# A transformer tower on one core: the beginning rebuilt, stages cut in pieces with steps of their own, the maxima's parts formed from PSUM, and the feed-forward's second product in 32-column tiles

## The chip, the core and the metric

The kernel runs on one core of one Trainium2 chip. The metric is the device time in microseconds. Engines: TensorE (PE; PEld is its weight load), VectorE (DVE), ScalarE (ACT), GpSimd (POOL) and SyncE (SP, which here only issues transfers).

## The reference

Four batches of 512 tokens with 256 features pass softmax attention with 16 heads, get a class token in front, then a decayed linear recurrence with 8 heads and a group norm, then a low-rank feed-forward, each of the last two behind a layer norm and with a residual.

```python
qkv = einsum('bysd,ed->byse', x, w_qkv) + b_qkv            # 16 heads of 16
attn = softmax(einsum('bhqd,bhkd->bhqk', q, k) / 4)
h = einsum('bse,oe->bso', attn @ v, w_out) + b_out
h = concatenate([cls_tok, h], axis=1)
# step t: S = g * S + k_t[:, None] * v_t[None, :];  y_t = S^T q_t
out = group_norm(y) * gn_weight + gn_bias
h = h + out @ Wo.T
P = layer_norm(h) @ U1                                     # 256 -> 64
H = gelu(P @ V1 + b1)                                      # 64 -> 1024
h = h + (H @ U2) @ V2 + b2                                 # 1024 -> 64 -> 256
```

## The kernel before

The softmax attention is a loop of 256 steps, 64 for each batch: 16 heads by 4 tiles. At step s TensorE makes two products. `mx_ps` is the score tile for the maxima of step s + 23 (`AHEAD`), which VectorE reduces over its rows (`negmax`, L1125). `st_ps` is the transposed score tile of step s, with the negated maximum as two extra rows of the operand; ScalarE takes its exponential (L835). Each of the two has two banks. Every fourth step the exponentials are multiplied with the values (`pv_ps`, four products in 32-column tiles). Queries and keys are split in three bf16 parts (`split`), which SyncE copies into the operands `qr` and `kr` by 12 transfers for each half of the heads. FQ, FK and FV (0 and 1) are the projections; for batch 0 they read x and the weights in float32, for later batches they are three products of high and low parts (`x_parts`, `weight_parts`).

Sixteen maxima make a group. VectorE splits them in two bf16 parts (`mparts`), stage MT transposes these on TensorE, VectorE copies them out (`mrows`, L903), and two transfers put them in the two rows of `qr`, for the group's score products.

The rest of the work is cut in stages, each a product on TensorE with a copy on VectorE or ScalarE, one batch behind the loop. VT to OP0 and OP1 is the output projection, LA and LB the layer norms; HT, RQ, RK, RV, KT, KV, SS, A and Y are the recurrence; GM, GV and GZ its norm, and WO its projection; HU, U1, H0 to H7 (with GELUs on ScalarE), Q0 to Q7 and V0, V1 the feed-forward. C stages are the class token's. NR divides by the row sums. Stages share three PSUM banks (`ps`); at the end they have eight.

The order on every engine comes from tables of step numbers: `AT` for each stage, `AT_FIRST` for batch 1's projections, `END` for what follows the last step. All engines walk the same list: in step s first the loop's own work, then the stages of the step. `banks()` gives each product its bank, and semaphores `full` and `drained` for each bank carry the waits. The queues are in order on each engine, so an instruction that waits holds all that stand behind it. `walk` has steps from -64; the opening is its negative part, in which batch 0 is projected, split and copied, and the first 23 maxima are taken.

```python
for it, t, step, todo in walk:      # VectorE
    m = step + AHEAD
    ...                             # reduce maximum m, split the group's parts
    for name, b in todo:
        stage(name, b)
```

## Time and profile before

| | us |
|---|---|
| median of 3 runs | 493.76 (493.13 to 498.9) |
| the profiled execution | 491.25 |
| its span, first to last instruction | 489.4 |

The profile shows one execution. Its span is 1.85 us under that execution's own time. Rows of it are in the section below; a busy share is an average over the opening, the loop and the end. A matmul's own time overlaps with its successor's, so the distance of starts says what one costs TensorE. One float32 matmul is two records.

### The profile page before, as it was taken

The numbers are of one execution on the slowest core, as the hardware profiler recorded it, in microseconds if no ns is written. First come the engines' busy times: TensorE is split into PE (matmuls) and PEld (weight loads), VectorE is DVE, ScalarE is ACT, GpSimd is POOL, SyncE is SP. The second block draws the span as 40 slices with busy tenths as digits, with TensorE's granted clock in tenths as the row PEclk, the third lists the DMA queues.
The fourth block names the chain that finished last, engine by engine and source line by source line (L and its number), as shares of the span: only waits on it lengthen the run. The fifth ranks groups of instructions, "written<-read, shape, count | busy, mean of one in ns | idle before, by whom it ended". The sixth has DMA issues, their size and how long they took to land.

```text
span 489.4 us, 7429 instructions
## 1 busy us (share of the span) xinstructions
PE 427.8 (87%) x2686; PEld 227.8 (47%) x2686; DVE 328.4 (67%) x705; ACT 247.4 (51%) x435; POOL 92.5 (19%) x91
## 2 busy tenths in 40 slices
PE   4588999998998988898998969898998887995787
PEld 2333333225666553335666533334565423584464
DVE  2978776887656799177657799188768842636572
ACT  2337667675662445666663436664453566410242
POOL 6427016104410022004510021001000020100130
PEclk9969999999998989999999999999999999999699
DMA  3665104033000310025000310033000000000011
GB/s 123 185 115 199 68 3 129 2 91 82 2 1 3 81 49 3 0 89 127 1 2 3 84 47 1 0 91 83 3 1 2 2 1 0 1 1 1 1 44 45
DMA packets 18380, 21.61 MB, mean 44 GB/s; under 512 B 2844, under 2 KB 17320, under 8 KB 18088
## 3 DMA queue, kind: packets, MB, share of 16 engines
q1 hardware_dynamic: 18344, 21.13, 15.2%
q8 instruction: 22, 0.36, 0.3%
q14 instruction: 14, 0.11, 0.1%
HBM read 6.31 MB, written 2.10 MB: 17 GB/s over the span
## 4 chain that ended last, share of the span: by engine, by line
PE 59%; DVE 29%; issue 5%; ACT 4%; DMA 1%; POOL 1%; SPq 0%; DVEq 0%; ACTq 0%; POOLq 0%
PE ps L442 26%; PE mx_ps L442 12%; DVE negmax L1125 10%; PE pv_ps L442 9%; PE st_ps L442 9%; DVE bst L871 2%; PE ps L478 1%; DVE qkf L988 1%; DMA hn<-xt 1%; DVE hn L971 1%; DVE h L1045 1%; PE ps L513 1%; ACT probs L835 1%; DVE h L923 1%; DVE mv L875 1%
## 5 line engine op out<-in xcount | busy, mean ns | idle before, releaser
L835 ACT ACTIVATE probs<-st_ps 128x512 f32<-128x512 f32 x256 | 145.8, 598 | 108.5 <-PE st_ps L442 107.0
L1125 DVE TENSOR_REDUCE negmax<-mx_ps 128x1 f32<-128x512 f32 x256 | 165.2, 682 | 49.2 <-PE mx_ps L442 48.1
L442 PE MATMUL mx_ps<-kr,qr 96*128 96x512 bf16 x256 | 101.2, 398 | 20.6 <-DVE negmax L1125 14.6
L442 PE MATMUL st_ps<-qr,kr 98*128 98x512 bf16 x256 | 97.3, 384 | 2.8 <-ACT probs L835 1.9
L442 PEld LDWEIGHTS mx_ps<-kr,qr 96*128 96x128 bf16 x256 | 24.7, 98 | 97.8 <-DVE negmax L1125 69.2
L442 PE MATMUL pv_ps<-probs,vaug 128*32 128x512 f32 x512 | 69.1, 612 | 0.0
L442 PEld LDWEIGHTS st_ps<-qr,kr 98*128 98x128 bf16 x256 | 24.8, 98 | 19.1 <-ACT probs L835 11.5
L1213 POOL TENSOR_TENSOR grs<-gvar,mhalf 128x2 f32<-128x2 f32 x4 | 2.8, 689 | 133.9 <-DVE gvar L1025 133.9
L1184 POOL TENSOR_TENSOR vaug<-vstage,fpack 128x512 f32<-128x512 f32 x8 | 10.7, 1332 | 83.2 <-PE pv_ps L442 83.2
L442 PE MATMUL ps<-hid 32*128 32x128 f32 (+1 forms) x228 | 18.7, 284 | 4.2 <-DVE qkf L988 4.2
L442 PEld LDWEIGHTS pv_ps<-probs,vaug 128*32 128x32 f32 x512 | 10.1, 108 | 25.7 <-issue 23.3
L1159 POOL TENSOR_TENSOR rstd<-rstd,mhalf 128x2 f32<-128x2 f32 x16 | 11.4, 713 | 56.0 <-DVE rstd L878 56.0
L442 PEld LDWEIGHTS ps<-hid 32*128 32x128 f32 (+1 forms) x228 | 16.4, 188 | 11.1 <-DVE qkf L988 6.4
L807 ACT ACTIVATE hid<-ps,rpack 128x512 f32<-128x512 f32 x19 | 12.2, 686 | 16.1 <-PE ps L442 16.1
L948 DVE TENSOR_TENSOR hid<-ps,rpack 128x512 f32<-128x512 f32 x12 | 8.3, 692 | 15.6 <-PE ps L442 15.6
L1199 POOL TENSOR_TENSOR qkf<-qkf,split 128x512 f32<-128x512 f32 x12 | 13.9, 1160 | 23.0 <-ACT qkf L748 23.0
L1205 POOL TENSOR_TENSOR split<-qkf,split 128x512 bf16<-128x512 f32 x12 | 13.9, 1161 | 20.5 <-ACT split L753 20.2
L442 PE MATMUL ps<-weights_high,z_high 128*128 128x256 f32 x56 | 12.6, 309 | 5.9 <-ACT z_high L784 5.7
L1167 POOL TENSOR_TENSOR weights_low<-hid,weights_high 128x512 fp32r<-128x512 f32 (+2 forms) x10 | 13.7, 1388 | 16.3 <-ACT weights_high L829 16.2
L940 DVE TENSOR_TENSOR hT_low<-ps,hT_high 128x512 fp32r<-128x512 f32 x12 | 7.7, 680 | 11.1 <-ACT hT_high L773 11.1
L746 ACT ACTIVATE split<-ps,hbias 128x512 bf16<-128x512 f32 x12 | 8.2, 688 | 13.6 <-PE ps L442 13.4
L442 PE MATMUL ps<-hn,hid 128*128 128x512 f32 x16 | 9.0, 727 | 6.1 <-DMA hn<-xt 6.1
(294 smaller groups left out, 747.0 us busy)
## 6 DMA issues: line engine op xcount, KB each, us to landing
qr<-split SPq DMA_DIRECT2D x48, 128.0 KB, 2.5
kr<-split SPq DMA_DIRECT2D x48, 128.0 KB, 2.4
hn<-xt SPq DMA_DIRECT2D x4, 512.0 KB, 4.1
hid<-weights SPq DMA_DIRECT2D x1, 1920.0 KB, 10.7
out_dram<-hn SPq DMA_DIRECT2D x6, 256.0 KB
rpack<-rest SPq DMA_DIRECT2D x1, 1223.0 KB, 5.4
hid<-front_weights SPq DMA_DIRECT2D x1, 512.0 KB, 3.9
qr<-mrows SPq DMA_DIRECT2D x32, 4.0 KB, 1.7
```

The lines of the kernel that those rows point to most:

```text
L442: return nc.tensor.matmul(o, a, b, start=start, stop=stop, skip_group_check=check)
L746: nc.scalar.activation(split[:, i, 0, half, :], bank(key)[:, :], ACT.Identity, bias=hbias[:, i, half:half + 1], scale=0.5).then_inc(first_ ...
L807: inc_drained(nc.scalar.activation(tails[b].hid[:, f, :], bank(key)[:, :], ACT.Gelu_apprx_tanh, bias=w("b1")[:, f:f + 1]), key)
L835: nc.scalar.activation(probs[:, kt % 2, j, :], st_ps[:, step % 2, :], ACT.Exp).then_inc(exp_done, 1)
L871: nc.vector.bn_stats(bst[:, q, :], tails[b].h[:, q, :]).then_inc(v_chain, 1)
L948: inc_drained(nc.vector.tensor_tensor(dst[:, ft, :].rearrange("p (a n) -> p a n", a=QT), bank(key)[:, :].rearrange("p (a n) -> p a n", a=Q ...
L1125: nc.vector.tensor_reduce(negmax[:, n % 2, m % GS:m % GS + 1], mx_ps[:, m % 2, :], AX, ALU.max, negate=True).then_inc(max_done, 1)
L1159: nc.gpsimd.tensor_tensor(rstd[:, at], rstd[:, at], mhalf[:, at], ALU.pow).then_inc(ln_rstd, 1)
L1167: nc.gpsimd.tensor_tensor(low, whole(name), high, ALU.subtract).then_inc(w_low, 1)
L1184: nc.gpsimd.tensor_tensor(vaug[:, :, heads, 0:HD], vstage[:, :, features].rearrange("p q (h d) -> p q h d", d=HD), bias, ALU.add)\
L1199: nc.gpsimd.tensor_tensor(qkf[:, i, :], qkf[:, i, :], split[:, i, 0, half, :], ALU.subtract).then_inc(qk_rest, 1)
L1205: nc.gpsimd.tensor_tensor(split[:, i, 2, half, :], qkf[:, i, :], split[:, i, 1, half, :], ALU.subtract).then_inc(qk_parts, 1)
```

## The change

- Opening: wq, wk and wv are loaded apart, x behind wq; batch 1's x goes to `h` rather than `hn`, at once. TensorE runs nine products of no use first (`WARM`) and eight more behind the projections (`WARM_AGAIN`). ScalarE forms the first bf16 part from PSUM, and a transfer starts when its part is there. VectorE makes two of the low weight parts and half of the fill of `kr`; GpSimd's copies of batch 1's x wait for the last split. The projections of batch 1 all run before step 0.
- Stages in pieces: a stage's table entry may be a tuple of steps, and its matmuls are dealt out to them (`Piece`, `mine`). All steps are new, the last iteration has a table of its own, and `END` is new.
- `VECTOR_BEHIND` and `SCALAR_BEHIND` name stages whose copy comes in the next step, behind that step's loop work. `VALUES_BEHIND` puts `pv_ps` behind the stages in two steps of 16.
- Maxima: MT transposes the float32 maxima themselves, and VectorE forms both parts from PSUM (L1035, L1036), where two instructions before MT and one behind it did so.
- Q: each of the 64-column products is two of 32 columns.

```diff
-    "FQ0": 7, "FK0": 11, "FQ1": 14, "FK1": 14, "FV0": 28, "FV1": 28, "VT": 5, "OP0": 8, "OP1": 8, "HT": 12,
...
-    "HU": 45, "U1": 48, "H0": 53, "H1": 53, "H2": 53, "Q0": 53, "Q1": 53, "H3": 53, "H4": 53, "Q2": 53, "Q3": 53,
...
+    "Q6": 52, "Q7": 52, "FK0": (11, 12), "VT": 6, "FK1": 21, "FV0": (37, 38), "FQ0": (8, 10, 11), "FV1": 42,
+    "RK0": 19, "OP0": 8, "OP1": 10, "FQ1": (14, 15, 16), "RQ0": 15, "RQ1": (18, 20), "HT": 13, "RV0": (16, 19, 20),
...
+AT_OPEN = {
+    "FQ0": 3, "FK0": 5, "FQ1": 6, "FK1": 7, "FV0": 8, "FV1": 8, "SQ0": 5, "SK0": 6, "SQ1": 7, "SK1": 9, "XS": 4,
+}
 AT_FIRST = {
-    "FQ0": -13, "FK0": -11, "FQ1": -6, "FK1": -5, "FV0": 19, "FV1": 24, "SQ0": -8, "SK0": -7, "SQ1": -3, "SK1": -3,
-    "XS": -19,
+    "FQ0": (-20, -19), "FK0": (-17, -17, -16), "FQ1": (-14, -13, -11), "FK1": -9, "FV0": (-4, -3, -3),
+    "FV1": (-4, -3, -2, -1), "SQ0": -14, "SK0": -12, "SQ1": -5, "SK1": -2,
 }
 END_FIRST = 4
...
+AT_LAST = {
+    "VT": 6, "HT": 12, "OP0": 8, "RK0": 16, "OP1": 8, "RQ1": 16, "RQ0": (13, 13, 16), "RK1": (14, 14, 15),
...
+VECTOR_BEHIND = ("A01", "A10", "FK0", "FQ1", "FV1", "H2", "H4", "H5", "H6", "H7", "HU0", "HU1", "KT0", "KV1", "Q1", "Q5", "RK1", "RV0", "SK0", "SQ1", "SS", "V1", "WO0", "XS")
+SCALAR_BEHIND = ("A02", "A03", "A10", "A11", "A12", "KV0", "KV1", "LB", "OP0", "Q0", "Q3", "Q4", "Q5", "Q7", "RK0", "RK1", "SK0", "SQ0", "SS")
+VALUES_FIRST, VALUES_BEHIND = (), (6, 10)
...
-REP, REP_FIRST = [32, 0], [-44, -40]
-V_COPY, V_COPY_FIRST = [40, 1], [-25, -3]
+REP = [30, 0]
+V_COPY = [44, 0]
+V_COPY_FIRST = [-40, -39]
 REST_LOAD, CLASS_NORM = 5, 25
-W_SPLIT = [-40, -40, -39, 30, 33, 34, 37, 38, 39, 40]
-X_LOAD, X_LOAD_FIRST = 61, -42
-
-
-def stages(it):
+W_SPLIT = [-62, -62, -57, 30, 30, 37, 37, 38, 38, 42]
+X_LOAD = 63
+WARM, WARM_AGAIN = 9, 8
+Piece = namedtuple("Piece", "at of")
+WHOLE = Piece(0, 1)
...
+        def walk_behind(names):
+            out, held = [], []
+            for it, t, step, todo in walk:
+                behind = [] if it == B else [entry for entry in todo if entry[0] in names]
+                out.append((it, t, step, held + [entry for entry in todo if entry not in behind]))
+                held = behind
+            return out
...
-            first = woff["wk"].stop
-            sp.dma_start(staged[0][:, 0:first], front_weights[:, 0:first]).then_inc(front_in, 16)
+            sp.dma_start(whole("wq"), front_weights[:, woff["wq"]]).then_inc(wq_in, 16)
             sp.dma_start(xT, xt[0]).then_inc(x_in, 16)
+            sp.dma_start(whole("wk"), front_weights[:, woff["wk"]]).then_inc(wk_in, 16)
             sp.dma_start(fpack[:, :], front).then_inc(small_in, 16)
-            sp.dma_start(staged[0][:, first:], front_weights[:, first:]).then_inc(wv_in, 16)
+            sp.dma_start(whole("wv"), front_weights[:, woff["wv"]]).then_inc(wv_in, 16)
+            sp.dma_start(x_next, xt[1]).then_inc(x_next_in, 16)
+            for half in range(2):
+                for i, part in (0, 0), (1, 0), (0, 1), (0, 2), (1, 1), (1, 2):
+                    n = 2 * half + i + 1
+                    sp.wait_ge((first_part, first_second, qk_parts)[part], n)
+                    for g in range(PARTS):
+                        if (Q_PART, K_PART)[i][g] == part:
+                            sp.dma_start((qr, kr)[i][g:KR:PARTS, HH * half:HH * (half + 1), :],
+                                         split[:, i, part, half, :]).then_inc(rep[half], 16)
             for it, t, step, todo in walk:
                 for half in range(2):
                     b = it + 1 - half
-                    if step == REP_FIRST[half]:
-                        b = 0
...
-                    pe.wait_ge(m_split, b + 1)
-                    pe.wait_ge(consts, 3)
-                    inc_full(nc.tensor.transpose(o[:, 0:P // 2].bitcast(BF16)[0:2 * GS, :],
-                                                 mparts[:, :, :].rearrange("p a b -> p (a b)"), identb[:, :]), key)
+                    pe.wait_ge(max_done, GS * (b + 1))
+                    pe.wait_ge(small_in, 16)
+                    inc_full(mm(o[0:GS, 0:P], negmax[:, b % 2, :], ident, True, True), key)
...
-                    i = f % 2
-                    last = mm(o[RANK * i:RANK * (i + 1), :], u2[:, f, :], tails[b].hid[:, f, :], f < 2, f >= FT - 2, True)
+                    for r in range(0, RANK, 32):
+                        at = RANK * (f % 2) + r
+                        last = mm(o[at:at + 32, :], u2[:, f, r:r + 32], tails[b].hid[:, f, :], f < 2, f >= FT - 2, True)
...
+            pe.wait_ge(warm_set, 1)
+            for _ in range(WARM):
+                mm(mx_ps[:, 0, :], split[:, 0, 2, 0, 0:P], split[:, 0, 2, 0, :], True, True)
+            for it, t, step, todo in walk_pieces:
+                if step % GS in VALUES_FIRST:
+                    values(step)
+                m = step + AHEAD
+                if m == -2:
+                    pe.wait_ge(first_part, 1)
+                    for _ in range(WARM_AGAIN):
+                        mm(mx_ps[:, 0, :], split[:, 0, 0, 0, 0:P], split[:, 0, 0, 0, :], True, True)
...
+            def weight_low(i):
+                dve.wait_ge(w_high, i + 1)
+                high, low = (part[:, woff[WEIGHTS[i][0]]] for part in weight_parts)
+                nc.vector.tensor_tensor(low, whole(WEIGHTS[i][0]), high, ALU.subtract).then_inc(w_low, 1)
+            nc.vector.memset(split[:, 0, 2, 0, :], 0.0).then_inc(warm_set, 1)
+            nc.vector.memset(kr[KR:KM, HH:NH, :], 1.0).then_inc(ones_done, 1)
+            weight_low(0)
...
-                    vlink(nc.vector.tensor_copy(split[:, i, 0, half, :], qkf[:, i, :]))
+                    dve.wait_ge(first_part, 2 * half + i + 1)
                     vlink(nc.vector.tensor_tensor(qkf[:, i, :], qkf[:, i, :], split[:, i, 0, half, :], ALU.subtract))
-                    vlink(nc.vector.tensor_copy(split[:, i, 1, half, :], qkf[:, i, :]))
+                    nc.vector.tensor_copy(split[:, i, 1, half, :], qkf[:, i, :]).then_inc(first_second, 1)
+                    dve.wait_ge(first_second, 2 * half + i + 1)
...
+                    rows = bank(key)[0:GS, 0:P]
+                    vlink(nc.vector.tensor_copy(mrows[:, 0, :], rows))
+                    inc_drained(nc.vector.tensor_tensor(mrows[:, 1, :], rows, mrows[:, 0, :], ALU.subtract), key)
...
-                    if m % GS == GS - 1:
-
-                        dve.wait_ge(max_done, m + 1)
-                        if n:
-                            wait_full(dve, ("MT", n - 1))
-                        vlink(nc.vector.tensor_copy(mparts[:, 0, :], negmax[:, n % 2, :]))
-                        nc.vector.tensor_tensor(mparts[:, 1, :], negmax[:, n % 2, :], mparts[:, 0, :],
-                                                ALU.subtract).then_inc(m_split, 1)
...
-            nc.gpsimd.memset(kr[KR:KM, :, :], 1.0).then_inc(ones_done, 1)
-            pool.wait_ge(ones_done, 1)
             nc.gpsimd.memset(mhalf[:, :], -0.5).then_inc(halves_set, 1)
+            pool.wait_ge(halves_set, 1)
             nc.gpsimd.memset(one[:, :], 1.0).then_inc(halves_set, 1)
+            pool.wait_ge(halves_set, 2)
+            nc.gpsimd.memset(kr[KR:KM, 0:HH, :], 1.0).then_inc(zeros_done, 1)
+            pool.wait_ge(zeros_done, 1)
```

SyncE at the start, before. `staged` (hid) holds the weights, `fpack` the biases.

```order
1 L378 DMA hid<-front_weights 128x1024
2 L379 DMA hn<-xt 128x1024
3 L380 DMA fpack<-front 128x388
4 L381 DMA hid<-front_weights 128x512
5 L395 DMA qr<-split 16x8x512 [waits qk_parts]
6 L395 DMA qr<-split 16x8x512 x5
7 L395 DMA kr<-split 16x8x512 [waits qk_parts]
8 L395 DMA kr<-split 16x8x512 x5
```

After: ahead of these waits stand six loads instead of four.

```order
1 L434 DMA hid<-front_weights 128x512
2 L435 DMA hn<-xt 128x1024
3 L436 DMA hid<-front_weights 128x512
4 L437 DMA fpack<-front 128x388
5 L438 DMA hid<-front_weights 128x512
6 L439 DMA h<-xt 128x1024
7 L447 DMA qr<-split 16x8x512 [waits first_part]
8 L447 DMA qr<-split 16x8x512 x2
9 L447 DMA kr<-split 16x8x512 [waits first_part]
10 L447 DMA kr<-split 16x8x512 x2
11 L447 DMA qr<-split 16x8x512 [waits first_second]
12 L447 DMA qr<-split 16x8x512
```

The first transfer of `split` waited for all three parts and now waits for the first alone, and the order is by part.

TensorE at the feed-forward of batch 0, before: `p_parts` products are H, `hid` products are Q.

```order
539 L442 MATMUL ps<-p_parts,weights_high 128x512 [waits drained0]
540 L442 MATMUL ps<-p_parts,weights_low 128x512
541 L442 MATMUL ps<-p_parts,weights_high 128x512 [waits drained1]
542 L442 MATMUL ps<-p_parts,weights_low 128x512
543 L442 MATMUL ps<-hid,rpack 64x512 [waits drained2]
544 L442 MATMUL ps<-hid,rpack 64x512 [waits drained0]
545 L442 MATMUL ps<-p_parts,weights_high 128x512 [waits drained0]
546 L442 MATMUL ps<-p_parts,weights_low 128x512
547 L442 MATMUL ps<-p_parts,weights_high 128x512 [waits drained1]
548 L442 MATMUL ps<-p_parts,weights_low 128x512
549 L442 MATMUL ps<-hid,rpack 64x512 [waits drained1]
550 L442 MATMUL ps<-hid,rpack 64x512 [waits drained0]
```

After, the same place, from H7 on.

```order
563 L504 MATMUL ps<-p_parts,weights_high 128x512 [waits drained1]
564 L504 MATMUL ps<-p_parts,weights_low 128x512
565 L504 MATMUL mx_ps<-kr,qr 128x512 [waits max_done]
566 L504 MATMUL st_ps<-qr,kr 128x512 [waits exp_done]
567 L504 MATMUL ps<-hid,rpack 32x512 [waits drained2,drained0]
568 L504 MATMUL ps<-hid,rpack 32x512
569 L504 MATMUL ps<-hid,rpack 32x512 [waits drained1]
570 L504 MATMUL ps<-hid,rpack 32x512
571 L504 MATMUL ps<-hid,rpack 32x512 [waits drained0]
572 L504 MATMUL ps<-hid,rpack 32x512
573 L504 MATMUL ps<-hid,rpack 32x512 [waits drained2]
574 L504 MATMUL ps<-hid,rpack 32x512
```

H and Q alternated in pairs within one step; now all eight H stand in step 50 and the Q behind them, in two halves each.

TensorE from batch 0's value projections to batch 1's, before.

```order
5 L442 MATMUL ps<-hid,hn 128x256 [waits wv_in,drained1]
6 L442 MATMUL ps<-hid,hn 128x256 x3
7 L442 MATMUL ps<-hid,hn 128x256 [waits wv_in,drained2]
8 L442 MATMUL ps<-hid,hn 128x256 x3
9 L442 MATMUL mx_ps<-kr,qr 128x512 [waits rep0]
10 L442 MATMUL mx_ps<-kr,qr 128x512
11 L442 MATMUL mx_ps<-kr,qr 128x512 [waits max_done] x9
12 L442 MATMUL ps<-x_high,weights_high 128x512 [waits x_low,drained0]
13 L442 MATMUL ps<-x_high,weights_high 128x512
14 L442 MATMUL ps<-x_high,weights_low 128x512 x2
```

After.

```order
9 L504 MATMUL ps<-hid,hn 128x256 [waits wv_in,drained1]
10 L504 MATMUL ps<-hid,hn 128x256 x3
11 L504 MATMUL ps<-hid,hn 128x256 [waits wv_in,drained2]
12 L504 MATMUL ps<-hid,hn 128x256 x3
13 L504 MATMUL mx_ps<-split 128x512 [waits first_part]
14 L504 MATMUL mx_ps<-split 128x512 x7
15 L504 MATMUL mx_ps<-kr,qr 128x512 [waits rep0]
16 L504 MATMUL mx_ps<-kr,qr 128x512
17 L504 MATMUL mx_ps<-kr,qr 128x512 [waits max_done] x2
18 L504 MATMUL ps<-x_high,weights_high 128x512 [waits w_low,x_low,drained0]
19 L504 MATMUL ps<-x_high,weights_high 128x512
20 L504 MATMUL ps<-x_high,weights_low 128x512
```

Eight products of no use stand ahead of the first maxima, and FQ0 of batch 1 begins after four maxima instead of eleven, with a maximum within it.

## Rows read from the trace of the kernel before

**Rows 1.** The page's part 1: busy us, share of the span, instructions of each engine.
```profile
PE 427.8 (87%) x2686; PEld 227.8 (47%) x2686; DVE 328.4 (67%) x705; ACT 247.4 (51%) x435; POOL 92.5 (19%) x91
```

**Rows 2.** Table of stretches: bounds in us, length, busy us (instructions) by engine, clock, DMA share, GB/s.
```profile
0.00:44.00 44.00, 29.82 (x82) 14.50 (x82) 29.67 (x45) 14.47 (x23) 23.75 (x22) 0.88 0.48 125
44.00:106.40 62.40, 59.44 (x318) 20.03 (x316) 48.14 (x93) 42.60 (x78) 14.58 (x12) 0.97 0.24 82
106.40:217.40 111.00, 102.55 (x656) 57.31 (x656) 76.34 (x167) 62.20 (x111) 20.18 (x20) 0.97 0.13 35
217.40:326.80 109.40, 99.75 (x657) 54.66 (x657) 76.32 (x167) 62.21 (x111) 20.20 (x20) 1.00 0.15 40
326.80:413.00 86.20, 75.66 (x541) 39.48 (x542) 58.53 (x136) 45.10 (x83) 7.18 (x9) 1.00 0.07 20
413.00:489.40 76.40, 60.54 (x436) 41.84 (x434) 39.37 (x101) 20.77 (x35) 6.57 (x9) 0.93 0.05 15
```

**Rows 3.** Timeline of the opening: start us, us, engine, line, what, count, idle time before.
```profile
6.14 9.01 PE L442 MATMUL ps<-hn,hid 128*128 128x512 f32 x16 [6.14 <-DMA hn<-xt]
...
9.93 0.69 ACT L748 ACTIVATE qkf<-ps,hbias 128x512 f32<-128x512 f32 x1 [0.80 <-PE ps L442]
...
13.02 3.89 SPq L395 DMA_DIRECT2D qr<-split  x6
...
16.80 1.64 DVE L897 TENSOR_TENSOR split<-qkf,split 128x512 bf16<-128x512 f32 x1
...
22.67 0.60 PE L442 MATMUL mx_ps<-kr,qr 96*128 96x512 bf16 x2 [4.06 <-DMA kr<-split]
...
23.56 7.65 DVE L1125 TENSOR_REDUCE negmax<-mx_ps 128x1 f32<-128x512 f32 x11
...
40.40 1.20 SPq L416 DMA_DIRECT2D qr<-mrows  x2
...
43.90 0.38 PE L442 MATMUL st_ps<-qr,kr 98*128 98x512 bf16 x1
```

**Rows 4.** The chain that ended last, merged: start us, us, engine, tile and line, count.
```profile
30.48 2.56 PE ps L442 x6
...
40.09 1.36 PE ps L442 x6
...
59.37 1.42 PE ps L442 x12
```

**Rows 5.** Timeline: the maxima's two parts on VectorE, at 50 us and at 85 us.
```profile
50.54 0.17 DVE L1132 CAST mparts<-negmax 128x16 bf16<-128x16 f32 x1
...
85.38 0.85 DVE L1132 CAST mparts<-negmax 128x16 bf16<-128x16 f32 x1
...
86.27 1.21 DVE L1133 TENSOR_TENSOR mparts<-negmax,mparts 128x16 bf16<-128x16 f32 x1
```

**Rows 6.** Timeline of TensorE and, last, ScalarE at the feed-forward of batch 0.
```profile
195.96 0.59 PE L442 MATMUL ps<-p_parts,weights_high 128*128 128x512 f32 x1
...
199.10 1.56 PE L442 MATMUL ps<-hid,rpack 128*64 128x512 f32 x4 [1.38 <-ACT hid L807]
...
201.72 1.45 PE L442 MATMUL ps<-hid,rpack 128*64 128x512 f32 x4
...
206.72 1.07 PE L442 MATMUL pv_ps<-probs,vaug 128*32 128x512 f32 x8
207.72 1.08 PE L442 MATMUL ps<-hid,rpack 128*64 128x512 f32 x4
...
198.26 1.84 ACT L807 ACTIVATE hid<-ps,rpack 128x512 f32<-128x512 f32 x3
```

**Rows 7.** Timeline of TensorE at A02 and at WO0, batch 0.
```profile
152.58 0.68 PE L442 MATMUL ps<-hid 32*128 32x128 f32 x7 [1.39 <-DVE qkf L988]
...
177.07 0.62 PE L442 MATMUL ps<-weights_high,z_high 128*128 128x256 f32 x2 [1.91 <-ACT z_high L784]
```

**Rows 8.** Timeline of TensorE behind the maxima's transpose at 120 us.
```profile
121.83 0.39 PE L442 MATMUL mx_ps<-kr,qr 96*128 96x512 bf16 x1 [1.21 <-DVE negmax L1125]
```

More of the change, by code:

```diff
@@ L442, in mm, with product @@
                 return nc.tensor.matmul(o, a, b, start=start, stop=stop, skip_group_check=check)
-            def product(o, a, b, left, right, low_ready=None, order=((0, 0), (0, 1), (1, 0))):
+            def product(o, a, b, left, right, mine, low_ready=None, order=((0, 0), (0, 1), (1, 0)), before=0, of=1):
                 pairs = [(a[i], b[j]) for i, j in order] if isinstance(a, list) else [(a, b)]
+                last = None
                 for n, (x, y) in enumerate(pairs):
-                    if n == len(pairs) - 1 and low_ready:
-                        low_ready()
@@ L452, in product @@
                     for k in range(KC):
-                        last = mm(o, x[:, k, left], y[:, k, right], n + k == 0, n + k == len(pairs) + KC - 2)
-                return last
-            def tokens_out(key, lhs, weights, i, low_ready=None):
+                        if mine(before + n * KC + k, of * KC * len(pairs)):
+                            if n == len(pairs) - 1 and k == 0 and low_ready:
+                                low_ready()
+                            last = mm(o, x[:, k, left], y[:, k, right], n + k == 0, n + k == len(pairs) + KC - 2)
```

306 lines of the change are left out of this document (188 added, 118 removed), and 12 rows, old and new, of tables (AT, AT_LAST).

## The prediction

> **What bounds the kernel now.** I read the page first, then the table of stretches, then the timelines of the places that the change touches. The page says that TensorE is busy for 87% of the span, VectorE for 67% and ScalarE for 51%, which by itself names no bound [rows 1]. The table of stretches then splits the 489.4 us into three parts with different limits [rows 2]. The opening, up to 44 us, has TensorE busy for 29.8 us at a clock of 0.88; a chain of copies and transfers sets it. The loop, 44 to 413 us, has TensorE busy for 337 us of 369 (its four rows added), or 91%: there it is nearly the bound, and what is left are its own waits. The end, 413 to 489.4 us, is a chain of small products and copies with 16 us of idle TensorE [rows 2]. An edit therefore pays where it shortens the opening chain or removes a TensorE wait; it pays nothing on ScalarE and GpSimd in the loop.
>
> **The opening.** Before, x lands at 6.0 and the first product starts at 6.14. The first maxima product runs at 22.67, and the first score product (st_ps, whose exponentials start the loop) at 43.90 [rows 3]. Between them the chain is: four projections; VectorE's four-step splits, the last stretched to 1.64 us; 12 transfers issued by SyncE at 0.65 us each (six took 3.89); 16 maxima; the parts, the transpose and two row transfers (issued at 40.40, used at 43.90, so 3.5 us) [rows 3].
> - Loads: wq and x are now 768 KB ahead of the first product where 1024 KB were. At the pace at which those came in (1 MB in some 4 us before 6.0) x lands 0.8 us earlier, at about 5.2.
> - Clock: nine dummy products run on TensorE from about 1 us. Six matmuls took 2.56 us at the low level early on and 1.36 us at the high one [rows 4], so they halve. FQ0, whose copy starts at 9.93 [rows 3], takes 1.7 us instead of 3.5. FQ0 then ends at about 7.0 and FV1 near 16, against 18.6.
> - Splits: ScalarE now forms the first part, straight from PSUM, and the transfers start part by part. I expect the first transfer near 8.0. ScalarE then waits for batch 1's x (near 9.2) and copies it twice, so FK0's first part ends near 11.0. Nine transfers come behind it: 11.1 + 9 x 0.65 = 16.9, and with the landing the first maxima product at about 18.8, or 3.9 us earlier. VectorE finishes its splits near 17.0, since nothing of GpSimd's reads beside them, and no longer delays the first maximum.
> - Maxima: before, 11 took 7.65 us, 0.695 each [rows 3], while FQ0 of batch 1 held TensorE for 2.56 us between them [rows 4]. From 19.4 us, 16 of them at 0.695 end at 30.5, plus 1 us for pieces of FQ0 to FK1 between them: 31.5, against 37.5 before. Two more maxima and the two-part copy from PSUM (0.4 us) give 33.4, and the 3.5 us of rows gives the first score product at about 36.9.
> That is **-7.0 us**. Bounds: -3 (the clock falls back before the maxima, see the rivals, and x is no earlier) to -9 (batch 1's x lands early enough not to hold FK0).
>
> **The loop, first 64 steps.** FV0 and FV1 of batch 1 leave steps 19 and 24 for steps -4 to -1, where VectorE's maxima are the limit and hide them. Their 12 matmuls took 1.42 us each time (FV0 in [rows 4]): **-2.8**; if the cover is gone, 0. The maxima's parts: VectorE's pair took 0.85 and 1.21 us beside GpSimd's weight copies at 85.38, against 0.38 us at 50.54 [rows 5]. The new pair reads PSUM and I take 0.4 us at any time: **-1.6** (0 to -2.5).
> The Trainium skill, SBUF — State Buffer, Who interferes with whom, states that a VectorE instruction with at most one SBUF input, outside the two-port modes, does not contend with GpSimd. By it the new pair is never stretched and the term is -1.6; were it stretched as the old one, the term would be 0. The old pair, whose inputs are in SBUF, is the one that is stretched [rows 5].
>
> **The loop, the feed-forward.** Before, H0 to H7 and Q0 to Q5 run in step 53 as pairs that wait for one another: H0 at 195.96, Q0 only at 199.10 after a wait of 1.38 us for the GELU, then Q pairs of 1.45 us; where a pair had nothing to wait for it took 1.08 [rows 6]. From H0 to the end of Q7, without the step's other products, it is 11.2 us for 7.7 us of work. After, all eight H stand in one row and are paced by the GELUs: the first starts 2.3 us behind H0, three take 1.84 us [rows 6], so H7 runs near 5.8 us, and eight Q follow without a wait in 4.0 us: 9.8. That is -1.4, twice: **-2.8** (0 to -6, if ScalarE has loaded its table earlier).
> The 32-column tiles themselves: four matmul passes of two 64-column products took 1.08 us, and eight passes of four 32-column ones 1.07 (pv_ps) [rows 6]. Two 64-column products already run side by side, so I take **0** (+0.5 for 64 more instructions to -0.8 for switches of width).
>
> **The loop, other waits.** Three places return in each of three iterations. WO0 waits for z_high, 1.91 us [rows 7]; GM and GV come a step earlier, and a step is 111 / 64 = 1.7 us, so I take -1.3 each, **-4**. A02 waits 1.39 us for a bank, which VectorE frees with A00's mask (qkf) and only behind the state update SS [rows 7]; A00 now stands ahead of SS on VectorE, which is loaded there: -1 each, **-3**. After a maxima transpose mx_ps waits for VectorE, 1.21 us [rows 8], and so in five places, at 120, 183, 231, 292 and 340 us, that I put at 0.9 to 1.9 each; VectorE now takes many stage copies one maximum later (VECTOR_BEHIND), and I take half of 6.9 us: **-3.4**. The end has the same waits once, and H and Q moved into others: **-2** (+1 to -5).
>
> **What is given back.** The loop's terms sum to -17.6. VectorE is busy for 76.3 us of 111 in the second iteration [rows 2], all in blocks, so some closed waits reappear in front of the next maximum. I give a third back, +5.9. No row gives this share; its ends are 0 and all.
>
> **Sum.** -7.0 - 17.6 - 2.0 + 5.9 = -20.7 us. The profiled execution took 491.25, 1.85 more than its span; less 20.7 that is 470.5. The median of the runs shown is 493.76, 0.5% above it, so the forecast is **472** for the median.
>
> **Rivals.**
> - The opening comes, the loop doesn't: each wait of TensorE is replaced by one on VectorE. For it speaks that maxima set the pace wherever TensorE has little to do (0.695 us for each, [rows 3]); against it, that VectorE idles for a third of each iteration. -7 - 2.8 - 1.6 = -11.4: 482. Chance 0.2.
> - The whole sum, nothing given back, and feed-forward and end at their favourable ends: -35: 458. Chance 0.12.
> - The dummies don't hold the clock. TensorE has about 1 us of idle time between the second eight dummies and the first maxima product, and maxima alone fill a third of its time; in the trace before it stayed at the low level from 22.7 to beyond 30 us through products of that kind [rows 4]. The four projections of batch 1 would take 2.56 us each and the maxima wait for them: +4 us on the forecast, 476. The Trainium skill, TensorE: Matmul & The Clock Gate, HAM oscillation, says that waits between bursts of products send the clock back to its lower level each time; by it this rival happens. Chance 0.13.
> - Slower: the banks run short. Three PSUM banks serve all stages, and a stage in pieces holds its bank for up to three steps, some 5 us. Eleven stages of an iteration are in pieces. If each makes the next product wait, in 33 places, it turns the gain into a loss from 20.7 / 33 = 0.63 us each; at 1 us it is +33 - 21: 506. For it: A02's wait of 1.39 us is already one for a bank [rows 7]. Against it: it is the one such place of an iteration that I found, and WO0's and mx_ps's are for data [rows 7, 8]. Chance 0.05.
> - The change does nothing measurable, its moves being neutral: 491 to 494. Chance 0.03.
> The forecast has the remaining 0.47.
>
> **Range and chances.** 459 to 485 takes in the forecast, the clock rival, the first rival and the edge of the favourable one. A measurement of this kernel can tell about 2%, so faster means under 483.9: the forecast, the clock rival, the favourable one and two thirds of the first, 0.85. Within 2%: 0.10. Slower: 0.05.
>
> **What would show it.** In the changed trace: the first product near 5.2 us with the clock at its high level, the first maxima product near 18.8, the first score product near 37; FQ0 of batch 1 in 1.4 us and not 2.6 if the clock rival is wrong; the L1035 and L1036 pair at 0.4 us everywhere; H0 to Q7 in under 10 us; WO0's wait below 1 us. I am wrong in kind if the opening is not shorter, or if the loop shows new waits of TensorE for free banks; wrong in size if the waits of mx_ps for VectorE grow by more than 6 us.

## The result, and the profile after

The changed kernel takes 457.24 us (median of 4 runs, 456.11 to 459.52), the kernel before in the same job 496.33 (493.13 to 504.08). The ratio is 0.924, with a 95% interval of 0.915 to 0.932; it leaves out the execution of 504.08 us, which fell in the slower state. The forecast was 472 us with a range of 459 to 485. The direction was right; the size was not, and the time lies below the range: the span fell from 489.4 to 455.8 us, by 33.6, where the sum of the prediction was 20.7.

The page's part 1 of the changed kernel answers to [rows 1]: TensorE is busy for 93% of the span where it was for 87%.

```profile
PE 422.1 (93%) x2783; PEld 225.4 (49%) x2783; DVE 324.6 (71%) x688; ACT 249.4 (55%) x440; POOL 86.8 (19%) x89
```

Where the time went is told by the table of stretches of the changed kernel, cut at the same points of the program as [rows 2]: the first score product, then every 64 steps, 3.6 us behind the start of the last score product, and the end. Its columns are those of [rows 2].

```profile
0.00:35.50 35.50, 32.27 (x123) 17.70 (x124) 26.96 (x43) 18.20 (x31) 19.68 (x22) 1.00 0.50 148
35.50:94.20 58.70, 56.81 (x298) 17.43 (x296) 46.16 (x89) 41.66 (x75) 12.04 (x10) 0.97 0.26 91
94.20:197.00 102.80, 99.27 (x676) 54.58 (x676) 76.67 (x164) 61.80 (x110) 20.55 (x20) 1.00 0.15 42
197.00:300.00 103.00, 99.27 (x676) 54.56 (x677) 76.73 (x164) 61.94 (x111) 20.69 (x20) 1.00 0.14 37
300.00:383.50 83.50, 76.34 (x552) 40.12 (x553) 58.85 (x133) 46.35 (x85) 7.25 (x9) 1.00 0.08 20
383.50:455.80 72.30, 58.19 (x460) 41.00 (x458) 39.23 (x101) 19.40 (x34) 6.58 (x9) 0.98 0.05 16
```

Subtracted row by row from [rows 2], the stretches give -8.5 (opening), -3.7, -8.2, -6.4, -2.7 and -4.1 us. The four in the middle are the loop: -21.0. There TensorE's idle time (length less busy) went from 31.6 to 16.3 us, and its busy time from 337.4 to 331.7. So 15 us of the loop's gain are waits that are gone, and nearly 6 are time in which the same products ran faster or stood elsewhere. In the two full iterations alone the waits that have a named releaser fell from 8.1 and 9.3 us to 3.1 in each. TensorE's wait for maxima is part of that: in the whole loop it fell from 10.8 to 5.0 us, in the opening from 4.0 to 1.7.

The second view cuts the two full iterations into quarters of 16 steps. Here is the kernel before, quarters two to four of its first iteration and two and three of its second; the columns are as above.

```profile
133.70:165.90 32.20, 30.82 (x252) 20.47 (x251) 20.62 (x43) 14.12 (x27) 2.32 (x2) 0.95 0.02 4
165.90:190.60 24.70, 21.19 (x147) 11.30 (x145) 22.49 (x58) 12.26 (x22) 5.73 (x7) 0.93 0.24 63
190.60:217.40 26.80, 24.95 (x116) 10.11 (x114) 13.89 (x26) 17.54 (x29) 0.00 (x0) 1.00 0.06 20
...
244.90:275.60 30.70, 29.31 (x252) 19.26 (x251) 20.63 (x43) 14.10 (x27) 2.32 (x2) 1.00 0.02 4
275.60:300.00 24.40, 19.88 (x146) 9.84 (x145) 22.39 (x58) 12.26 (x22) 5.74 (x7) 1.00 0.24 63
```

Quarters two to four of the first iteration in the changed kernel:

```profile
117.40:147.80 30.40, 29.60 (x243) 19.09 (x242) 21.52 (x42) 15.89 (x30) 5.82 (x5) 1.00 0.01 2
147.80:171.70 23.90, 22.66 (x171) 13.06 (x171) 21.68 (x56) 13.41 (x26) 5.74 (x7) 1.00 0.26 68
171.70:197.00 25.30, 23.88 (x132) 9.23 (x130) 14.33 (x26) 17.46 (x29) 0.00 (x0) 1.00 0.12 40
```

The third quarter is the one to look at. It had 3.5 us of idle TensorE (24.70 less 21.19), 4.5 in the second iteration, and has 1.2 now, though it holds 24 more matmuls: FV0 and FV1 of the next batch, which the table moved from step 28 to 37, 38 and 42. FK1 and RQ1 went from the first quarter to the second.

The columns "0.95" and "0.93" of the first iteration before are the second thing to see. Cut in stretches of 3 us, the kernel before shows where they come from (TensorE only: length, busy us, records, granted clock):

```profile
153.00:156.00 3.00, 3.00 (x22) 0.56 0.05 11
...
177.00:180.00 3.00, 2.93 (x14) 0.54 0.00 0
...
264.00:267.00 3.00, 3.00 (x33) 1.00 0.02 3
...
288.00:291.00 3.00, 3.00 (x26) 1.00 0.03 5
```

Behind A02's wait (152.58) and WO0's (177.07, both in [rows 7]) the clock went to its low level. One iteration later it did not, behind waits of the same kind. The first iteration took 111.0 us and the second 109.4 [rows 2]: by this comparison the two falls cost 1.6 us. In the changed kernel both full iterations have a clock of 1.00 and are within 0.2 us of one length.

The places that the prediction named, in the changed kernel. On top the opening (all engines), then A02's wait and that of a later A stage, WO0's first wait, and the feed-forward on TensorE; the columns are those of [rows 3]:

```profile
5.22 7.55 PE L504 MATMUL ps<-hn,hid 128*128 128x512 f32 x16
...
18.10 0.60 PE L504 MATMUL mx_ps<-kr,qr 96*128 96x512 bf16 x2 [0.15 <-DMA kr<-split]
...
31.33 0.27 DVE L1035 CAST mrows<-ps 16x128 bf16<-16x128 f32 x1
...
31.63 0.28 DVE L1036 TENSOR_TENSOR mrows<-ps,mrows 16x128 bf16<-16x128 f32 x1
...
136.51 1.16 PE L504 MATMUL ps<-hid 32*128 32x128 f32 x16 [0.33 <-DVE qkf L1123]
...
145.54 1.16 PE L504 MATMUL ps<-hid 32*128 32x128 f32 x16 [0.28 <-DVE qkf L1123]
...
158.71 0.47 PE L504 MATMUL ps<-weights_high,z_high 128*128 128x256 f32 x2 [0.33 <-ACT z_high L904]
...
175.04 0.47 PE L504 MATMUL ps<-p_parts,weights_high 128*128 128x512 f32 x1 [0.16 <-DVE p_parts L1193]
...
177.59 0.50 PE L504 MATMUL ps<-p_parts,weights_high 128*128 128x512 f32 x1 [0.92 <-ACT hid L927]
...
184.71 1.06 PE L504 MATMUL ps<-hid,rpack 128*32 128x512 f32 x8
```

The waits that answer to [rows 7] fell from 1.39 to 0.33 and from 1.91 to 0.33 (1.48 in the last iteration, at 361.22). A02's wait did not go without a trace: a later A stage, which had no wait before, now waits 0.28 us for its bank (145.54), and the A stages' waits for a bank add up to 1.8 us in three iterations where they were 4.2. From H0 to the end of Q7 it is 10.7 us (175.04 to 185.77), 1.5 of them other work of the loop: 9.2, where [rows 6] gave 11.2. The maxima's parts are 0.27 and 0.28 us at every one of their 16 places; before they were 0.17 each in the median and up to 0.85 and 1.21 [rows 5].

At last the groups of maxima, before and after (busy us, mean ns, idle time of the engine before them and what ended it), the first fence of the kernel before, the second of the changed one. The wait of TensorE for VectorE fell from 14.6 to 6.7 us, while VectorE waits longer for TensorE ahead of its maxima, 56.5 us where it was 48.1. So the closed waits did not come back as waits for maxima.

```profile
L1125 DVE TENSOR_REDUCE negmax<-mx_ps 128x1 f32<-128x512 f32 x256 | 165.2, 682 | 49.2 <-PE mx_ps L442 48.1
L442 PE MATMUL mx_ps<-kr,qr 96*128 96x512 bf16 x256 | 101.2, 398 | 20.6 <-DVE negmax L1125 14.6 <-DMA kr<-split 4.1
```

```profile
L1260 DVE TENSOR_REDUCE negmax<-mx_ps 128x1 f32<-128x512 f32 x256 | 165.4, 681 | 57.2 <-PE mx_ps L504 56.5
L504 PE MATMUL mx_ps<-kr,qr 96*128 96x512 bf16 x256 | 99.0, 389 | 8.9 <-DVE negmax L1260 6.7 <-DMA kr<-split 0.2
```

### The profile page after: what moved, and what is told of

Read it like the earlier page. It is cut to its first block and busy times, and to the rows that moved or that the text cites. A ratio compares the mean times of both kernels' runs of the same rounds, so it can differ in the third digit from the quotient of the medians.

```text
span 455.8 us, 7624 instructions
## 1 busy us (share of the span) xinstructions
PE 422.1 (93%) x2783; PEld 225.4 (49%) x2783; DVE 324.6 (71%) x688; ACT 249.4 (55%) x440; POOL 86.8 (19%) x89
## 5 line engine op out<-in xcount | busy, mean ns | idle before, releaser
L1260 DVE TENSOR_REDUCE negmax<-mx_ps 128x1 f32<-128x512 f32 x256 | 165.4, 681 | 57.2 <-PE mx_ps L504 56.5
L504 PE MATMUL mx_ps<-kr,qr 96*128 96x512 bf16 x256 | 99.0, 389 | 8.9 <-DVE negmax L1260 6.7
L504 PE MATMUL pv_ps<-probs,vaug 128*32 128x512 f32 (+1 forms) x518 | 72.5, 607 | 0.0
L504 PEld LDWEIGHTS pv_ps<-probs,vaug 128*32 128x32 f32 (+1 forms) x518 | 13.4, 109 | 17.6 <-issue 14.4
L866 ACT ACTIVATE split<-ps,hbias 128x512 bf16<-128x512 f32 x16 | 11.0, 688 | 10.6 <-PE ps L504 9.8
L1337 POOL TENSOR_TENSOR split<-qkf,split 128x512 bf16<-128x512 f32 x12 | 14.0, 1164 | 10.7 <-ACT split L873 10.2
L1075 DVE TENSOR_TENSOR hT_low<-ps,hT_high 128x512 fp32r<-128x512 f32 x12 | 7.7, 677 | 10.1 <-ACT hT_high L893 10.1
L1123 DVE TENSOR_TENSOR qkf<-ps,rpack 128x512 f32<-128x512 f32 x15 | 10.1, 684 | 4.4 <-PE ps L504 3.9
L923 ACT COPY y<-ps 128x512 f32<-128x512 f32 x7 | 4.1, 587 | 16.3 <-PE ps L504 16.3
L1297 POOL TENSOR_TENSOR weights_low<-hid,weights_high 128x512 fp32r<-128x512 f32 (+2 forms) x8 | 10.7, 1343 | 11.2 <-ACT weights_high L950 10.6
```

The costliest lines, as they stand in the source:

```text
L504: return nc.tensor.matmul(o, a, b, start=start, stop=stop, skip_group_check=check)
L866: nc.scalar.activation(split[:, i, 0, half, :], bank(key)[:, :], ACT.Identity, bias=hbias[:, i, half:half + 1], scale=0.5).then_inc(first_ ...
L1075: inc_drained(nc.vector.tensor_tensor(low[:, ft, :], bank(key)[:, :], high[:, ft, :], ALU.subtract), key)
L1123: inc_drained(nc.vector.tensor_tensor(masked[j].rearrange("p (a n) -> p a n", a=QT), bank(key)[:, :].rearrange("p (a n) -> p a n", a=QT), ...
L1260: nc.vector.tensor_reduce(negmax[:, n % 2, m % GS:m % GS + 1], mx_ps[:, m % 2, :], AX, ALU.max, negate=True).then_inc(max_done, 1)
L1297: nc.gpsimd.tensor_tensor(low, whole(name), high, ALU.subtract).then_inc(w_low, 1)
```

## The experiments

Each is judged by the span of its profiled execution, stretch by stretch, against the changed kernel's 455.8 us or the 489.4 before. The theories are those of the prediction (terms that add up, with or without a third given back) and the rivals that the two traces raised. The ratios are to the kernel before in the same job. A span is that of one execution, and the executions of one kernel differ by 2 to 7 us (the changed kernel 454.3 to 457.7, the one without dummies 455.4 to 460.8), so a difference of spans is good to some 3 us; where the median says something else, it is given. A stretch is compared only with the same stretch.

### Without the later copies

```diff
-VECTOR_BEHIND = ("A01", "A10", "FK0", ...)
-SCALAR_BEHIND = ("A02", "A03", "A10", ...)
-VALUES_FIRST, VALUES_BEHIND = (), (6, 10)
+VECTOR_BEHIND = ()
+SCALAR_BEHIND = ()
+VALUES_FIRST, VALUES_BEHIND = (), ()
```

> The changed kernel with VECTOR_BEHIND, SCALAR_BEHIND and VALUES_BEHIND empty: every copy of VectorE and ScalarE stands again in the step of its product, and the value products ahead of the stages; the steps, the pieces, the opening and the end stay. Changed kernel: span 455.8 us. Theory A, the loop's terms are independent and nothing is given back: the term for the maxima that wait for VectorE comes back, +3.4 us, span about 459. Theory B, a third of every closed wait is given back: +2.3, span 458. Theory C, the new steps only fit together with the later copies: more than the term, +6 or more, span 462 or above, and the waits of the maxima products for VectorE (6.7 us in the changed kernel) go above the 14.6 us of the kernel before.

Measured: 465.21 us, ratio 0.945 (0.940 to 0.950), span 461.8, which is +6.0 (by the medians +8.0). The two full iterations take 105.5 and 105.6 us instead of 102.8 and 103.0:

```profile
94.60:200.10 105.50, 101.17 (x676) 53.74 (x677) 76.82 (x163) 62.07 (x111) 20.78 (x20) 1.00 0.15 42
```

Its group of maxima products, to be read beside the one of the changed kernel above:

```profile
L504 PE MATMUL mx_ps<-kr,qr 96*128 96x512 bf16 x256 | 99.0, 389 | 10.5 <-DVE negmax L1260 8.8 <-DMA kr<-split 0.2
```

The size is theory C's, but the sign that it named is missing: the wait for VectorE went only to 8.8 us and not above 14.6. The lists are worth 6 us in this arrangement, 2.6 above their term, and only a third of that shows as a wait of the maxima products.

### The old steps under the new opening

```diff
-AT = {"Q6": 52, ..., "FV0": (37, 38), ..., "WO0": 40, ..., "H0": 50, ...}
+AT = {"FQ0": 7, ..., "FV0": 28, ..., "WO0": 40, ..., "H0": 53, ...}   # the table of the kernel before
-VECTOR_BEHIND = (...)
-SCALAR_BEHIND = (...)
-VALUES_FIRST, VALUES_BEHIND = (), (6, 10)
+VECTOR_BEHIND = SCALAR_BEHIND = ()
+VALUES_FIRST, VALUES_BEHIND = (), ()
```

> The changed kernel with the old table of steps AT (so whole stages, H and Q in pairs again, WO0 and A02 at their old steps) and the three lists of later copies empty; opening, two-part copy from PSUM, FV0 and FV1 of batch 1 in the opening, last iteration and end stay as changed. Theory A (terms add up): of the 21.1 us that the loop gained, 4.4 are FV0, FV1 and the parts, 2.7 are the last iteration; the other 14 come back, span about 470, and the opening still gives its first score product at 35.5 us. Theory B (a third given back): the four terms that the table carries are 2.8 + 4 + 3 + 3.4 = 13.2, two thirds of that 9: span 465.

Measured: 472.88 us, ratio 0.964 (0.956 to 0.973), span 471.1, +15.3. Theory A said 470, B 465. The opening is unchanged. The full iterations are back at the length of [rows 2], and the clock falls again, here in both:

```profile
93.10:204.70 111.60, 103.57 (x676) 57.52 (x676) 76.27 (x164) 62.22 (x110) 20.21 (x20) 0.97 0.13 35
204.70:315.00 110.30, 101.95 (x676) 56.10 (x676) 76.27 (x163) 62.31 (x110) 20.19 (x20) 0.98 0.15 39
```

So the table and the lists carry the gain of both full iterations, and all of it: 111.6 and 110.3 us against 102.8 and 103.0. The new opening, the parts from PSUM and the last iteration are separate from it. Theory A's 470 was made from the measured gain of the loop, so the agreement says that the gains of different places add up; it does not say that the single terms of the prediction were right.

### The stages whole

```diff
     def place(t, name, b, at, now):
-        steps = at if isinstance(at, tuple) else (at,)
+        steps = at[-1:] if isinstance(at, tuple) else (at,)
```

> The changed kernel with every stage whole: where the tables give a stage several steps, all of its products stand in the last one; nothing else is changed. The prediction gave the pieces no term of their own. Theory A (only the listed waits count): 0 to +1 us, span 456 to 457. Theory D (the pieces spread TensorE's work so that VectorE's maxima and ScalarE's exponentials never run dry, and that is what the sum missed): +3.5 us or more, span 459 or above, most of it in the opening and in the first half of each iteration.

Measured: 463.06 us, ratio 0.939 (0.936 to 0.943), span 461.4, +5.6. Theory D holds in size, A falls: the pieces have a value of their own, to which the prediction gave no term. D looked for it in the opening and the first half of each iteration. Its places are the opening (38.3 us to the first exponential instead of 36.0), 0.8 and 0.5 us in the full iterations and 1.8 in the last one. The opening of this variant shows how (TensorE, columns as in [rows 3]):

```profile
23.20 0.39 PE L504 MATMUL mx_ps<-kr,qr 96*128 96x512 bf16 x1 [0.57 <-DVE negmax L1260]
23.29 0.76 PE L504 MATMUL ps<-x_high,weights_high 128*128 128x512 f32 x2
...
24.81 0.60 PE L504 MATMUL mx_ps<-kr,qr 96*128 96x512 bf16 x2
25.99 0.39 PE L504 MATMUL mx_ps<-kr,qr 96*128 96x512 bf16 x1 [0.57 <-DVE negmax L1260]
```

A whole projection of 1.5 us makes VectorE run out of maxima, and then TensorE waits 0.57 us for VectorE twice in 3 us. Dealt out over the steps, the same matmuls stand inside those waits.

### The later copies alone, in the kernel before

```diff
-            for it, t, step, todo in walk:                            # ScalarE, VectorE
+            for it, t, step, todo in walk_behind(SCALAR_BEHIND):
+            for it, t, step, todo in walk_behind(VECTOR_BEHIND):      # without WO0
```

> The kernel before with one part of the change alone: VectorE and ScalarE take the copies of the two lists one step later (all of VECTOR_BEHIND but WO0, and all of SCALAR_BEHIND). Kernel before: span 489.4. Theory A: -3.4 us, span 486. Theory B: -2.3, span 487. Theory C (the lists only fit the new steps): 0 or slower, span 489 or above.

Measured: 506.19 us, ratio 1.027 (1.022 to 1.032), span 503.8: 14.4 us slower than the kernel before. Nearly the same lists (here without WO0, and with the value products where they were) are a gain of 6.0 at the new steps and a loss of 14.4 at the old. Its second iteration takes 115.6 us (109.4 before). A02 waits longer for the bank that VectorE frees, now one step later, another A stage waits too, and the clock falls to 0.90 in that quarter. The second quarter of the second iteration:

```profile
247.80:283.10 35.30, 32.24 (x253) 21.79 (x252) 21.01 (x43) 14.19 (x28) 2.32 (x2) 0.90 0.03 9
```

A02's wait on TensorE's timeline there (the other one, at 281.33, is 0.83 us):

```profile
267.56 2.08 PE L455 MATMUL ps<-hid 32*128 32x128 f32 x16 [2.23 <-DVE qkf L1001]
```

### FV0 and FV1 back at step 28

```diff
-    "FV0": (37, 38), ... "FV1": 42,
+    "FV0": 28, ... "FV1": 28,
```

> The changed kernel with FV0 and FV1 of the next batch back at step 28, whole, as before the change; WO0, GM and GV stay at their new steps. Changed kernel: span 455.8 us, WO0 waits 0.68 us for z_high in each of the first two full iterations, and TensorE is idle for 1.2 us in their third quarters. Theory A, the prediction's: WO0's wait is short because GM and GV come a step earlier; nothing changes, span 456 and WO0's wait stays under 1 us. Theory E: these twelve matmuls now stand in the stretch in which TensorE used to wait for the group norm, and fill it; without them WO0 waits 2 us or more again, twice, +3 to +4 us in all, span 459 to 460, and more where the clock falls behind the wait, as it did behind the same wait at 177 us in the kernel before (0.54).

Measured: 466.32 us, ratio 0.943 (0.937 to 0.950), span 463.1, +7.3. Theory E holds and was still too small. The second and third quarter of the first iteration, and the third of the second:

```profile
117.20:150.40 33.20, 32.40 (x267) 21.95 (x266) 21.47 (x42) 17.02 (x32) 5.83 (x5) 1.00 0.01 2
150.40:175.50 25.10, 21.44 (x148) 9.93 (x147) 22.13 (x57) 12.43 (x23) 5.74 (x7) 0.93 0.25 65
...
257.40:282.00 24.60, 21.60 (x148) 11.04 (x147) 21.76 (x56) 12.33 (x23) 5.73 (x7) 0.93 0.25 65
```

The timeline of TensorE at WO0:

```profile
268.32 0.47 PE L496 MATMUL ps<-weights_high,z_high 128*128 128x256 f32 x2 [1.61 <-ACT z_high L896]
```

The 24 matmuls cost 2.8 and 2.9 us where they are put and gave nothing back where they were taken from: the third quarter grew from 23.9 to 25.1 and 24.6 us. There TensorE idles for 3.7 and 3.0 us again, and the clock is at 0.93. WO0 waits 1.61 us although GM and GV keep their earlier steps. So by this experiment these steps were worth 0.3 us of WO0's wait (1.91 to 1.61), and FV0 and FV1 the other 1.3.

### H and Q in pairs again

```diff
-    "H0": 50, "H1": 50, ... "Q0": 51, ... "Q6": 52, "Q7": 52,
+    "H0": 53, "H1": 53, "H2": 53, "Q0": 53, "Q1": 53, "H3": 53, ... "Q6": 54, "Q7": 54,
```

> The changed kernel with H0 to H7 and Q0 to Q7 in the old order and at the old steps (53 and 54, in pairs that wait for one another), nothing else. The prediction's term is 1.4 us in each of two iterations. Theory A: +2.8 us, span 458.6, the wait of Q0 for H0's GELU back at 1.4 us. Theory B (a third of it was given back elsewhere): +1.9. Theory F: the steps that H and Q left are as full as those they went to, and the whole fourth quarter of an iteration stays 25.3 us: 0.

Measured: 464.79 us, ratio 0.940 (0.933 to 0.947), span 463.4, +7.6: the fourth quarter takes 28.9 us instead of 25.3, twice. The wait for the GELU is back at its old size, but a second one stands behind it, of V0 for the copy of Q's result:

```profile
180.41 1.54 PE L496 MATMUL ps<-hid,rpack 128*32 128x512 f32 x8 [1.40 <-ACT hid L919]
...
192.09 1.10 PE L496 MATMUL ps<-rpack,y 128*128 128x256 f32 x4 [1.25 <-ACT y L926]
```

V0 was at step 56 in the kernel before and is at 55 now, which fits Q's new steps and not the old; besides, `SCALAR_BEHIND` has Q7, whose copy V0 waits for, and takes it a step later. Which of the two makes the second wait was not run. From before to after, this quarter went from 26.8 to 25.3 us. That is 1.5, close to the term of 1.4; undoing it alone costs 3.6. A single part that is undone in an arrangement fitted around it is not worth what undoing it costs.

### Without the dummy products

```diff
-WARM, WARM_AGAIN = 9, 8
+WARM, WARM_AGAIN = 0, 0
```

> The changed kernel without the 17 dummy products on TensorE (WARM and WARM_AGAIN 0). Changed kernel: first product 5.2 us, first maxima product 18.1, first score product 35.5, clock 1.00 up to there. Theory A: the low level costs FQ0 1.8 us on the chain, and the four projections of batch 1 take 2.56 us each instead of 1.36 beside the maxima: first score product at about 38 to 40, span 458 to 460. Theory G: the maxima's pace on VectorE (0.695 us each) hides the slow projections and only FQ0 counts: 37.3, span 457.5. Theory H: the clock comes up by itself in FK0 to FV1 and the transfers set the time: 36, span 456.

Measured: 458.57 us, ratio 0.928 (0.921 to 0.935), span 455.4. The medians differ by 1.3 us and the intervals overlap, so no difference from the changed kernel is shown. The opening lies between the theories: the first score product is at 36.67 us, 1.2 later. The rest is told by stretches (TensorE: bounds, length, busy us, records, clock), first of the kernel without the dummies:

```profile
36.67:94.00 57.33, 55.43 (x298) 1.00 0.27 93
...
60.00:63.00 3.00, 2.44 (x14) 1.00 0.04 8
```

And the changed kernel at the same place:

```profile
60.00:63.00 3.00, 2.94 (x13) 0.62 0.02 3
```

In these two executions the changed kernel loses in its first 64 steps what the dummies win: the clock falls to 0.62 at 60 us. Without the dummies it does not fall there, and the 64 steps take 57.3 us instead of 58.7. The same wait, of 0.50 us for VectorE, stands in both kernels at nearly the same place (it ends at 59.66 and at 60.82), so whether the clock falls behind it is not decided by the wait alone; the falls of [rows 2] had the same habit. What else decides it stays open.

### An attempt to go further

```diff
-    "H3": 50, "H4": 50, "H5": 50, "H6": 50, "H7": 50, "Q0": 51, ... "Q5": 51,
+    "H3": 51, "H4": 51, "H5": 51, "H6": 51, "H7": 51, "Q0": 52, ... "Q5": 52,
```

> An attempt to go further: the changed kernel with H0 to H2 at step 50, H3 to H7 at 51 and Q0 to Q7 at 52, so that the maxima and score product of a step stand where TensorE now waits 0.92 us for the first GELU, between the third and fourth H. Theory A (waits are independent): -1 us in each of two iterations, span 454. Theory F (the products that fill the wait are missing in the next step, where TensorE waits for the exponentials or the maxima instead): 0, span 456. Slower if the Q now wait for GELUs that ScalarE does later: +1 to +2.

Measured: 467.6 us, ratio 0.946 (0.941 to 0.952), span 465.9: 10.1 us slower than the changed kernel. ScalarE's timeline says why. In the changed kernel it loads two tables in an iteration:

```profile
175.55 1.28 ACT L927 ACT_TABLE_LOAD   x1
176.85 4.75 ACT L927 ACTIVATE hid<-ps,rpack 128x512 f32<-128x512 f32 x8
181.61 1.28 ACT L956 ACT_TABLE_LOAD   x1
```

In this one there are two more:

```profile
176.21 1.28 ACT L919 ACT_TABLE_LOAD   x1
...
179.37 1.28 ACT L948 ACT_TABLE_LOAD   x1
180.66 0.60 ACT L948 ACTIVATE probs<-st_ps 128x512 f32<-128x512 f32 x1
181.28 1.28 ACT L919 ACT_TABLE_LOAD   x1
```

TensorE waits for the first of the later GELUs:

```profile
183.31 0.53 PE L496 MATMUL ps<-p_parts,weights_high 128*128 128x512 f32 x1 [3.17 <-ACT hid L919]
```

A step border between the H puts an exponential between the GELUs, and each change of function is a table load of 1.28 us. An iteration pays four instead of two. Two loads and an exponential are 3.16 us, and TensorE waits 3.17. In the two full iterations its waits for GELUs grew from 1.8 to 7.3 us; that is 5.5 of the 10.1. The rest goes with a clock of 0.94 and 0.89 in the two fourth quarters, where it was 1.00; how much the clock alone costs there was not separated. All three theories missed this price. Both kernels keep the eight H of a batch without an exponential between them, and it pays. Value products between H2 and H3, which might fill the 0.92 us without that price, were not tried.

## Why the prediction was wrong

**The step that failed is the give-back.** The prediction took a third of the loop's 17.6 us back (+5.9), because VectorE works in blocks and closed waits might reappear there. Almost nothing reappeared. The prediction's four terms for waits (feed-forward, WO0, A02, maxima) had 13.2 us in all and 8.8 after the discount. TensorE's waits for the same releasers fell in the loop by 12.2: for maxima from 10.8 to 5.0 us, for z_high from 5.7 to 2.1, for the banks and masks of the A stages from 4.2 to 2.4, for GELUs from 2.8 to 1.8. The maxima are where the prediction looked for the return, and there more went than its term of 3.4. What did come back are new small waits of the A stages, 0.5 us in an iteration. Waits outside the four terms fell by 3 us more. The share rested on no row, and it should have been an end of the range rather than part of the sum.

It is not the whole miss. Forecast and result are 12.9 us of span apart: 5.9 the give-back, 3.4 that the loop gained beyond its full 17.6, 2.1 in the end and 1.5 in the opening. Without the give-back the forecast would have been 466, still 9 above the result. Two slips of the sum stand beside this: 470.5 and half a per cent are 473 and not 472, and the terms of the favourable rival give -33 and not -35, so about 461 and not 458.

**A term was missing: FV0 and FV1 of the next batch.** The two lines of the table that move them from step 28 to steps 37 to 42 had no working in the prediction, which treated only batch 1's. They fill the wait for the group norm. From before to after, the second and third quarter together got shorter by 2.6 us in the first iteration and by 0.8 in the second, while the second quarter took on FK1 and RQ1 (an estimate of 2.8 us, from 1.36 and 1.42 us for projections in [rows 4]). Undone, the move cost 7.3 us.

**Another was missing: the clock in the loop.** The prediction weighed the clock only for the opening. In [rows 2] the first full iteration reads 0.97 and 111.0 us beside 1.00 and 109.4; a part of the gain was visible there, 1.6 us, since it hangs on the two waits of [rows 7]. The Trainium skill (TensorE: Matmul & The Clock Gate, HAM oscillation) tells of a kernel whose products come in short bursts that the wait for a transfer between them sends the clock back to its low level each time. The waits here are for other engines. The trace agrees at 153 and 177 us, and disagrees at 264 and 288, where waits of the same kind left it at 1.00.

The other terms, by their own numbers:

- **Opening, -7.0: measured -8.5.** The steps came as said: first product at 5.22 (5.2), first maxima product at 18.10 (18.8), first score product at 35.5 (36.9). Undoing the pieces cost 2.3 us of it; the prediction had them only as 1 us inside its sum for the maxima. The clock rival did not occur, with the dummies or without them.
- **Maxima's parts, -1.6: mis-sized.** Each is 0.27 or 0.28 us everywhere, so they are never stretched, but the old ones took 0.17 in the median of 16, so the new pair is 0.2 us longer where nothing disturbed the old one. The term counted only the stretched places. The change of the parts by itself was not run.
- **H and Q, -2.8: right.** 9.2 us for the block where 9.8 was forecast, and -1.5 and -1.4 in the fourth quarters.
- **WO0, -4: right in size, wrong in cause.** -1.58, -1.58 and -0.43 are -3.6, but with FV0 and FV1 back at step 28 GM and GV account for 0.3 of the 1.58.
- **A02, -3: right for A02, too large for the A stages.** 1.39 to 0.33 is -1.06 per iteration, but the new wait for a bank (0.28) and one of 0.19 for a mask at 140.04 take 0.5 back, which leaves -0.6. The second iteration's second quarter gained only 0.3 us net, as FK1 and RQ1 moved into it while FV0 and FV1 left.
- **Later copies, -3.4: too small, and not a term at all.** Undone, they cost 6.0 here; put alone into the kernel before, 14.4; the prediction took them as something that acts alone.
- **FV of batch 1, -2.8: fits.** The first 64 steps are 3.7 us shorter and hold 2.6 us less of TensorE's work (59.44 to 56.81); the fall of the clock at 60 us took back up to 1.4 of it, as the kernel without dummies shows. This part was not undone by itself.
- **32-column tiles, 0: fits, not tested apart.** Q7 takes 1.06 us in eight matmuls (184.71), where it took 1.08 in four [rows 6].
- **End, -2: measured -4.1.** Cut in stretches of 17 us, the end before has one with a clock of 0.70 (447 to 464 us), the end after has one of 0.90 (417 to 434), so the clock is part of it. How much comes from the new `END` stays open.

Of the rivals, the favourable one (458, chance 0.12) is the nearest in time, in part by luck. Its first condition, nothing given back, came true nearly; the second, the feed-forward at -6, did not, and terms that the prediction had not made up for it. Its opposite, banks that run short, left little trace in the changed kernel: the waits for a bank that I found in an iteration are A02's 0.33 us, the 0.28 of the later A stage and the 0.92 between the H. The last two are new, which the prediction named as a sign of being wrong in kind, but the wait between the H took the place of one of 1.38, and together they come to 2.7 us in the run, where 20.7 would have made the change a loss. It did come true where only half of the change was made, in the kernel before with the lists.

Undone one by one, lists, pieces, FV and H with Q cost 6.0, 5.6, 7.3 and 7.6 us, 26.5 together. Without the 4.1 us that the pieces cost in the opening and the last iteration it is 22.4. Undone together, those two places kept, they cost 15.3. By the medians it is 30.4 against 15.6, so the difference does not hang on single executions. That is the reverse of a give-back, which would make each part alone worth less than its share. It fits that each part sits where the others left room, so that removing one leaves the others in the wrong place; for the H and Q a second wait shows this, for the rest it is argued.

## What to carry to other kernels

Where the bound engine is busy for nine tenths and the others have slack, sum its waits and don't discount them without a row; the open question is which work fills a wait. Read every moved line of a table, and ask of each moved product what stood idle where it goes. Undoing one part of this fitted order measured more than its share, and adding one part alone turned a gain of 6 us into a loss of 14, so test such parts in both directions.
